# Own chunks every seven tiles instead of every eight, with the remaining earlier tiles at the end

### Which function is being tuned?

```python
def _gated_scan(lam, z):      # m_t[d,k] = lam[k]*m_{t-1}[d,k] + z_t[d]
    ...
lam = jax.nn.sigmoid(lam_logit)
z = jnp.einsum('btd,ed->bte', layernorm(x), W)
m = _gated_scan(lam, z)
h = z + jnp.einsum('btdk,k->btd', m, eta)
x = x + layernorm(h, gamma, beta)                # 16384 rows of 2048
...
u = fwht(layernorm(x) * SU_ug) / SCALE           # feed-forward, 8192 inner
v = silu(u @ W_gate.T * ...) * (u @ W_up.T * ...)
x = x + fwht(v * SU_dp) / SCALE @ W_down.T * ...
```

### Which lines change?

The order becomes one own chunk and six earlier tiles, sixteen times, and then the 16 earlier tiles that are left. On TensorE the two transpose halves of a chunk move behind the sums of the tile after it, the last products of the chunk before are split into two parts around them, the state updates are issued one slot behind as before but after the products of their slot, and the last chunk's state update leaves the correction block. GpSimd handles own tiles at odd places of a pair as well.

```diff
--- before.py
+++ after.py
@@ -33,15 +33,17 @@
     tiles = []
     for j in range(TC):
         tiles.append(("O", j))
-        tiles += [("P", 7 * j + p) for p in range(7)]
-    return tiles
+        tiles += [("P", 6 * j + p) for p in range(6)]
+    return tiles + [("P", p) for p in range(6 * TC, PREV)]
 
 
 XTILES = tile_order()
 OWN_AT = [n for n, (kind, _) in enumerate(XTILES) if kind == "O"]
 PREV_AT = [n for n, (kind, _) in enumerate(XTILES) if kind == "P"]
 
-Z_BY = [0, 4, 13, 22, 31, 40, 49, 58]
+
+PERIOD = 7
+Z_BY = [0, 0, 10, 20, 30, 40, 50, 58]
 
 
 
@@ -326,38 +328,42 @@
 
         def own_state(j, s):
             pe.wait_ge(ac_z, 4 * j + s + 1)
-            ins = pe.matmul(pcl[s][0:68, :], clpad[:, 64 - 4 * j:132 - 4 * j],
-                            z[j][:, s * 512:(s + 1) * 512], start=(j == 0), stop=(j == TC - 1))
-            if s == 3 or j == TC - 1:
-                ins.then_inc(pe_cl, 1)
+            pe.matmul(pcl[s][0:68, :], clpad[:, 64 - 4 * j:132 - 4 * j],
+                            z[j][:, s * 512:(s + 1) * 512], start=(j == 0), stop=False)
 
         pe.wait_ge(dv_step, 1)
         for n in range(NX):
-            j, d = n // 8, n % 8
-            if d == 0:
+            j, d = n // PERIOD, n % PERIOD
+            if j < TC and d == 0:
+                if j:
+                    own_z(j - 1, Z_BY[6], Z_BY[7])
+                continue
+            prev_sums(n)
+            if j == TC and d == 0:
+                own_z(j - 1, Z_BY[6], 64)
+            if j < TC and d == 1:
                 if j == 0:
                     pe.wait_ge(s_const, 16 * 3)
                 own_transposes(j, 0)
                 if j:
                     own_z(j - 1, Z_BY[7], 64)
                 own_transposes(j, 1)
-                continue
-            prev_sums(n)
-            if d == 2 and j:
+            if j < TC and d >= 2:
+                own_z(j, Z_BY[d - 1], Z_BY[d])
+            if d == 2 and 1 <= j <= TC:
                 if j == 1:
                     pe.wait_ge(dv_set, 1)
                 for s in range(4):
                     own_state(j - 1, s)
-            own_z(j, Z_BY[d - 1], Z_BY[d])
-        own_z(TC - 1, Z_BY[7], 64)
 
 
         pe.wait_ge(dv_pp, 1)
         for s in range(4):
             for c in range(DC):
-                pe.matmul(pcl[s][0:68, :], pppad[:, c * 68:(c + 1) * 68],
-                          wz[:, c * D + s * 512:c * D + (s + 1) * 512], start=False, stop=False)
-            own_state(TC - 1, s)
+                ins = pe.matmul(pcl[s][0:68, :], pppad[:, c * 68:(c + 1) * 68],
+                                wz[:, c * D + s * 512:c * D + (s + 1) * 512], start=False,
+                                stop=(c == DC - 1))
+            ins.then_inc(pe_cl, 1)
 
 
 
@@ -562,7 +568,7 @@
                       csum[:, :].rearrange("p (o k) -> p o k", o=1).broadcast_to([128, DC, 4])
                       ).then_inc(dv_pp, 1)
         for s in range(4):
-            dv.wait_ge(pe_cl, TC + s)
+            dv.wait_ge(pe_cl, s + 1)
             dv.tensor_copy(clm[:, s * 512:(s + 1) * 512], pcl[s][0:68, :]).then_inc(dv_clm, 1)
 
 
@@ -1015,11 +1021,12 @@
             r = rs[:, 2 * (p % 2):2 * (p % 2) + 2]
             step(gp.tensor_tensor(r, veps[:, :], nhalf[:, :], ALU.pow))
             wait_step()
-            own = XTILES[2 * p][0] == "O"
-            if own:
-                gp.tensor_scalar(rso[:, p // 4:p // 4 + 1], r[:, 0:1], -1.0, 1.0, ALU.mult,
-                                 ALU.mult).then_inc(gp_rs, 1)
-            for n in ((2 * p + 1,) if own else (2 * p, 2 * p + 1)):
+            for n in (2 * p, 2 * p + 1):
+                if XTILES[n][0] == "O":
+                    j = XTILES[n][1]
+                    gp.tensor_scalar(rso[:, j:j + 1], r[:, n % 2:n % 2 + 1], -1.0, 1.0, ALU.mult,
+                                     ALU.mult).then_inc(gp_rs, 1)
+                    continue
                 i = XTILES[n][1]
                 if i == 0:
                     gp.wait_ge(dv_ew, 4)
```

### Where does the old version spend its time?

The page is one execution under the profiler, slowest core; times in us unless marked ns, Lnnn a source line. Parts: engine busy times, 40 slices in busy tenths (PEclk is TensorE's granted clock), DMA queues, the critical chain, the costliest instruction groups (busy, mean ns, idle before and its releaser), DMA issues.

```text
span 3492.3 us, 43459 instructions; the slowest of 8 cores (3485.1 to 3492.3 us)
## 1 busy us (share of the span) xinstructions
PE 3157.4 (90%) x16304; PEld 1450.8 (42%) x16304; DVE 1339.5 (38%) x1628; ACT 795.8 (23%) x1057; POOL 399.2 (11%) x744
## 2 busy tenths in 40 slices
PE   0788773368999999999999999999999999999999
PEld 0444431133444444444444444444444444444444
DVE  1887865865555555555555411111100110101011
ACT  1222214462333333333333322222210000000000
POOL 1444434530000000000000000000000000000000
PEclk9999985569999999999999999999999999999999
DMA  9999963342454444545455442332339879688674
GB/s 178 174 188 193 189 153 120 121 176 96 160 191 174 181 170 177 191 169 188 162 184 190 151 139 103 132 116 91 106 103 265 232 199 272 189 240 245 175 204 121
DMA packets 352628, 594.17 MB, mean 170 GB/s; under 512 B 13796, under 2 KB 276068, under 8 KB 317156
## 3 DMA queue, kind: packets, MB, share of 16 engines
q1 hardware_dynamic: 301232, 422.61, 37.4%
q0 software_dynamic: 32256, 134.23, 16.9%
q10 hardware_dynamic: 18936, 34.55, 3.1%
HBM read 557.78 MB, written 100.66 MB: 189 GB/s over the span
## 4 chain that ended last, share of the span: by engine, by line
PE 80%; DMA 8%; DVE 4%; issue 3%; POOL 2%; ACT 1%; another core or an unknown queue 1%; DVEq 0%; POOLq 0%; ACTq 0%; SPq 0%
PE bank L440 50%; PE bank L478 25%; DMA ring<-xfull 5%; DVE bst L548 2%; PE bank L425 2%; DMA xt<-xown 1%; DMA xo<-xown 1%; PE pz L321 1%; POOL xt L1039 1%; DVE ubf L584 1%; DVE uT_s L584 1%; DVE bst L591 0%; ACT xh L779 0%; PE pcl L358 0%
## 5 line engine op out<-in xcount | busy, mean ns | idle before, releaser
L440 PE MATMUL bank<-uT_s,wcb 128*128 128x512 bf16 x8192 | 1818.7, 380 | 20.2 <-ACT wcb L791 13.4
L440 PEld LDWEIGHTS bank<-uT_s,wcb 128*128 128x128 bf16 x8192 | 802.8, 98 | 991.5 <-issue 31.0
L478 PE MATMUL bank<-wr,vb 128*128 128x512 bf16 x4096 | 884.2, 379 | 0.0
L650 DVE SCALAR_TENSOR_TENSOR vch<-bank,vscT,silb 128x512 bf16<-128x512 f32 x256 | 192.3, 751 | 1079.1 <-PE bank L440 1074.4
L478 PEld LDWEIGHTS bank<-wr,vb 128*128 128x128 bf16 x4096 | 400.8, 98 | 483.3
L801 ACT ACTIVATE silb<-bank,wsgT 128x512 f32<-128x512 f32 x256 | 175.9, 687 | 1035.1 <-PE bank L440 1035.1
L687 DVE TENSOR_TENSOR ye<-bank,wsd_b 128x512 f32<-128x512 f32 x64 | 39.8, 684 | 810.0 <-PE bank L478 810.0
L548 DVE BATCH_NORM_STATS2 bst<-ring 128x6 f32<-128x512 bf16 x448 | 272.6, 671 | 102.6 <-DMA ring<-xfull 102.3
L321 PE MATMUL pz<-wz,xnT 128*128 128x512 bf16 x1024 | 255.5, 395 | 17.4 <-ACT xnT L736 17.4
L791 ACT CAST wcb<-wst 128x1024 bf16<-128x1024 f32 x256 | 265.7, 1041 | 4.1 <-PE bank L440 2.7
L1071 POOL DMA_DIRECT2D v_dram<-vch x64 | 48.3, 755 | 1604.7 <-DVE vch L650 1264.7
(11 more groups left out here) (89 smaller groups left out, 1457.3 us busy)
## 6 DMA issues: line engine op xcount, KB each, us to landing
wst<-wug SPq DMA_DIRECT2D x128, 1024.0 KB, 6.3
wr<-wdh_dram SPq DMA_DIRECT2D x256, 512.0 KB, 5.9
win<-wdn SPq DMA_DIRECT2D x32, 2048.0 KB, 9.7
ring<-xfull POOLq DMA_DIRECT2D x112, 512.0 KB, 17.6
v_dram<-vch POOLq DMA_DIRECT2D x64, 512.0 KB, 4.2
wdh_dram<-who POOLq DMA_DIRECT2D x32, 1024.0 KB, 5.2
vb<-v_dram SPq DMA_DIRECT2D x32, 1024.0 KB, 8.6
xo<-xown SPq DMA_DIRECT2D x16, 1024.0 KB, 11.5
```

Source lines behind the costliest of these rows:

```text
L440: ins = pe.matmul(out[:, :], wcb[w][:, c * 128:(c + 1) * 128], uT_s[:, c * T + g * 512:c * T + (g + 1) * 512], start=(c == 0), stop=(c == ...
L478: ins = pe.matmul(pd[grp % 2][t][:, :], vb[tb % 2][:, c * 512 + t * 128:c * 512 + (t + 1) * 128], wr_mov(n % 8, k), start=(c == 0), stop=( ...
L650: dv.scalar_tensor_tensor(vch[jc % 2][:, g * 512:(g + 1) * 512], pu[r][:, :], vscT[:, jc:jc + 1], silb[n % 2][:, :], ALU.mult, ALU.mult).t ...
```

### How long did it take before?

| | before |
|---|---|
| median of 3 runs | 3583.97 us (3493.84 to 3722.36) |
| the profiled execution's own time | 3493.85 us |
| its span on the slowest core | 3492.3 us |
| TensorE busy | 3157.4 us (90%) |
| VectorE busy | 1339.5 us (38%) |
| ScalarE busy | 795.8 us (23%) |
| GpSimd busy | 399.2 us (11%) |
| W products of the own chunks, L321 | 255.5 us, 1024 matmuls |
| sums of the earlier tiles, L297 | 61.1 us, 1792 matmuls |
| statistics of the earlier tiles, L548 | 272.6 us, 448 operations |

### Faster or slower?

The kernel now needs 0.99% more time.

The change makes the kernel slower: 1.0099 of the kernel before, 95% interval 1.0069 to 1.0129. The two undisturbed executions took 3524.13 and 3532.89 us against 3493.81 and 3493.84 before; the medians (3649.77 of 4 runs, up to 3865.43, against 3538.9) also hold executions in which cores were slowed, and say nothing about the change. The profiled execution has a span of 3522.6 us against 3492.3, 30.3 us more.

The account below looks back on a forecast made before the run. Loads bound the first stage up to about 465 us; the correction starting 6.8 us earlier plus 0.9 us of dropped updates, less 1.7 to 3 us at half clock, nets 5 to 6 us: 3488 against 3493.84 us, range 3474 to 3570.

Parts of the forecast that it names:

- the first: First stage, up to about 465 us: bound by loads, last earlier tile lands as now, seven-tile period takes about 21.9 us.
- The 21.9: First stage: length in us of a seven-tile period, taken as seven eighths of the present 25 us.
- The slower side: First stage, strongest opposite case: ring freed late, 16 periods lose about 0.7 us each, net +6 us, 3500 us.
- TensorE's 20 us of work in a period: First stage: 13.9 us products, 2.4 sums, 2 transposes and state updates, 1 to 2 waits; it just keeps up.
- TensorE's estimate: First stage: TensorE needs about 20 us in a period of about 21.9 us, so it just keeps up.
- The tail: End of first stage: last statistics end near 468.2 us, the last own chunk is long done, correction starts near 473.2.
- the half clock: Start of the correction: TensorE, little used for 16 tiles, starts at half clock; about 1.7 to 3 us come back.
- the gain of the tail: End of first stage: correction starts 6.8 us earlier, because the last own chunk's products are long done.
- the forecast one: Whole kernel: net gain of 5 to 6 us, 3488 us against 3493.84; later stages only shift.

### Why was the prediction wrong?

**The main cause.** The own chunk is loaded too late for a period of seven tiles. Its load is issued only when the chunk before has been centred; it lands some 10.6 us later (median), and VectorE, which takes all tiles in order, stands still until then. The centring of that chunk in turn waits: ScalarE first copies out a quarter of the previous chunk's z, whose last product (the 48th) stands behind the sums of the last earlier tile. Those sums need weights from statistics that VectorE completes only after the own chunk's: `aggregate(n - 1)` stands behind the statistics of tile n. From the start of the own statistics to the centring this took 10.5 to 13.3 us (7.9 to 9.5 before); with 2.0 us of centring and the load it is a loop of 20 to 28 us, 24.1 in the mean on core 3, where the same kernel with two own loads in flight needs 21.3. VectorE waited 95.2 us for own chunks against 5.7, the DMA share from 300 to 350 us fell from 1.04 to 0.92, and the last earlier tile came late. The proof is one edit: with two own loads in flight the changed kernel took 0.9986 of the kernel before (0.9963 to 1.0009) instead of 1.0099, and its correction started 30.5 us earlier. The same edit in the kernel before gave 0.9999 (0.9988 to 1.0009).

**The step that failed** was the first: "bound by its loads, so the last earlier tile lands when it does now, and a period of seven tiles gets seven eighths of 25 us, about 21.9". It shortened a period that was bound by DMA and asked only whether TensorE could follow. The loop of the own load was no term of the sum and no rival. It was about 22 us long where it closed, and hidden behind a period of 25 us. It could have been read ahead of time: right after the start the chain of waits of the kernel before goes through it twice.

```profile
110.97 2.00 ACT xb L729
...
113.03 11.78 DMA xo<-xown
...
132.96 2.00 ACT xb L729
...
135.02 12.12 DMA xo<-xown
```

From one centring to the next it is 22.0 us there (22.3 in the second turn), already no less than the 21.9 that the new period offered, and the change also moved the 48th product from the last but one earlier tile to the last. From the own statistics to the centring the changed kernel then took 10.5 to 13.3 us instead of 7.9 to 9.5.

The 21.9 itself was off by a little. An own load has 1024 KB and that of an earlier tile 512 KB, so a period falls from 4608 to 4096 KB, which is eight ninths and not seven eighths: 22.2 us as an estimate. Against a loss of 30 us this does not count.

**The slower side was looked for in the wrong place.** The prediction let TensorE's 20 us of work in a period grow past 21.9 through copy waits and clock dips, with a net loss of 6 us. TensorE's estimate was right: with two own loads in flight the closest centrings are 20.0 us apart, with the same work in the same order. It did get dips of its clock in the changed kernel, but behind its waits for the weights. In the turn of the chain from 219.32 to 245.94 us, ten products took 4.29 us where ten at the full clock take 2.18, after 4.24 us of waiting. In the four stretches of 50 us from 150 to 350 us the granted clock was 0.90, 0.90, 1.00 and 0.90 there, and 1.00, 0.97, 0.97 and 0.97 on the same core with two own loads in flight: most of the dips went with the waits.

**The tail was sized rightly, but it began later.** From the start of the last statistics to the correction 7.4 us were expected (465.8 to 473.2); in the changed kernel it is from 502.18 to 509.31, 7.1 us. The correction starts at the half clock and took 15.8 us against 14.7 of before with its four state updates: 1.1 us more, where 0.8 to 2.1 were expected. But the last earlier tile lands later. Even with two own loads in flight the last statistics start at 471.4 us against 464.6 before (means of cores 0 to 3 of one profiled execution each; the kernel before with the same edit has 467.6, so some 3 us of it can be chance). That takes the gain of the tail away: the correction starts at 478.5 against 478.0 us. The interval of that kernel's time, 0.9963 to 1.0009, holds no gain at all as well as the forecast one. Some of the lateness is in the first periods, where the DMA share from 90 to 150 us is 0.86 against 0.93 on core 3, about 4 us of loads as an estimate. What holds these loads back was not isolated. On that core the first W products start at 103.8 us, where the kernel before had run four at 78.0 and went on at 96.1, as the new deal puts none behind the first sums.

**Which half of the change costs.** Neither alone as much as both: eight tiles with the changed order on TensorE took 1.0025 (1.0012 to 1.0038), seven tiles with the transposes ahead of the sums 0.9998 (0.9984 to 1.0013). With three numbers of the deal changed in the changed kernel, so that the 48th product stands one tile earlier, it was 1.0032 (1.0018 to 1.0046): two thirds of the loss came with the deal of the products, where the transposes stand behind the sums. The place of the 48th product alone is not the cause. Moved behind the last sums in the kernel with the transposes ahead, it left the time at 1.0014 (1.0004 to 1.0025) and the start of the correction at 478.4 us (479.0 without the move, 478.0 before). One part of the difference can be read from the timelines: the changed kernel runs eight products between the last sums and the end of that quarter of z, the kernel with the one product moved runs one, and from the own statistics to the centring it took 10.46 against 8.96 us. What the place of the transposes adds was not settled: in the changed kernel they start 0.3 to 0.8 us after the centring, hardly later than in the kernel before (0.3 us).

The Trainium skill says, on the page Perfetto Trace Analysis, in the section Optimization Strategy, that a gap which keeps repeating on the engine that should be saturated can mean too few buffers for the next tile. Here VectorE's gap did repeat, 14 times with up to 10.9 us, and the loads thinned out with it, but the second buffer was there and free; what was missing was the issue of its load, and the number of buffers never changed between 1.0099 and 0.9986.

### What carries over to other kernels?

Before a period that one resource bounds is made shorter, list every loop through the engines that closes once per period (a load issued only after a use, statistics in order, a copy ahead of the next use) and read its length from a place where it runs free, such as the first periods; a loop that is hidden at 25 us can bind at 22. Where a load goes ahead into one of two buffers, look at which use its wait names: if it waits for the use of the other buffer, only one load is ever in flight. Where work is dealt out by a table, see which entry completes a unit that another in-order engine waits for, and what that entry stands behind.

### What did the runs show of the hardware?

After a wait of 4.24 us TensorE ran ten 512-column products at 0.43 us each (4.29 us), at a granted clock of 0.50 from 238.60 to 243.00 us, which is the 1.2 GHz level; the 18 products in the period behind that took 4.04 us, 0.22 us each, at 1.00 (2.4 GHz) from 243.30 to 247.30 us. The Trainium skill, page TensorE: Matmul & The Clock Gate, section "Wait — 56ns, not 53.3ns?", puts back-to-back 512-column matmuls at 426.7 ns cold and 215.7 ns warm; by that, the trace agrees. In the changed kernel TensorE was busy 4.74 of the 19.30 us ahead of the correction, at a granted clock of 0.50, and the 64 correction products took 15.79 us. Where it had worked without a gap up to the correction (eight tiles in a period, transposes behind the sums), the same 64 took 13.97 us at a granted clock of 1.00.
